# Weighting the gathered attention rows on ScalarE instead of VectorE in a graph network kernel

## The chip, the cores and the metric

The kernel runs on one core of one Trainium2 chip. The metric is the device time in microseconds of one execution.

## The reference

There are 12500 nodes with 64 features and 200000 edges, sorted by their target. The first layer is an attention over edges; the second (edge MLP, sum by target, node MLP) is not touched by the change.

```
h = relu(layernorm(x)) @ W
e = leaky_relu(s_src[src] + s_tgt[tgt], 0.2)
m = segment_max(e, tgt)
e_exp = exp(e - m[tgt])
h_prime = segment_sum(h[src] * (e_exp / denom[tgt]), tgt)
x = x + elu(h_prime)
```

The kernel divides once at a segment's end, so the attention phase sums `e_exp * h[src]` and, in a 65th column, `e_exp` alone.

## The kernel before

The attention phase is one block of five engine programs. Edges lie in 128 runs, one to a partition, of L = 1568 edges; a chunk is J = 16 edges of every partition, so there are C = 98 chunks. `in_turns` runs turn 0 unrolled and then a loop; a turn holds two chunks, b = 0 and 1, each with buffers of its own: `rows[b]` (16 gathered rows of 65 numbers per partition, a part of the tensor `work`), `sums[b]` (also in `work`), `idx[b]`, `expd[b]`, `expo[b]`, `tgt_e[b]`.

What each engine does for a chunk, in the order of its own program:

- **GpSimd (POOL).** It waits for `idx_ready[b]` and for `s_sums[b]` of the chunk that had this buffer before, then issues 16 indirect gathers (L256), each of one node row per partition into `rows[b]`.
- **ScalarE (ACT).** It waits for PE's transposes and copies them to `hot_t` (two CASTs, L555), signalling `s_tpc`; waits for `s_diff`, takes the exponential of `expd[b]` (128x32, L561) and signals `s_exp`; waits for the gathered rows and copies the indices of the chunk two ahead into `idx[b]` (L253, `stage`). The next thing in its program is L555 of the following chunk, which stands behind all of this.
- **VectorE (DVE).** It waits for PE's scores (`s_pick`) and picks the target's score of each edge (16 times L601), adds counts (L605), waits for the gathered rows, makes scores, running maximum and differences (L611 to L618, signal `s_diff`), builds the one-hot tensors of the chunk two ahead (`hot`, two L572), waits for `s_exp`, multiplies columns 0 to 63 of `rows[b]` by the weights in four instructions of four rows each (L625), waits for these, copies the weights into column 64 (L629) and the maximum into `sums` (L630), and runs the segmented sum, 16 dependent instructions (L633), after which `s_sums[b]` frees `rows[b]` and lets the store go. L633 of one row waits for that of the row before, by `V` and `Steps.link`.
- **TensorE (PE).** Transposes of the one-hot rows (L669), count matmuls (L674, these need `s_cntd` of the chunk before), and, after `s_tpc`, the score matmuls (L680, fp32, 32 records a chunk), signal `s_pick`.
- **SyncE (SP).** It stores `sums[b]` to `att_sums` (L692) when `s_sums[b]` has come.

So there is a loop through three engines: rows landed, L611 to L618, L561, L253, L555 of the next chunk, L680 of the next chunk, L601 of the next chunk, L611 of the next chunk. Beside it runs POOL's own row of gathers, two buffers deep.

After the last chunk come repairs of the runs' borders, a gather of the sums by node, then the edge and node stages.

Of the kernel before, what the change touches and what calls it, by code (L numbers as in the profile page):

```python
# [31 lines left out]
def in_turns(engine, n, turn):  # L32

    turn(0)
    with engine.Fori(1, n) as t:
        turn(t)
# [14 lines left out]
def freed(engine, sem, count):  # L51

    if not (isinstance(count, int) and count == 0):
        engine.wait_ge(sem, count)
# [7 lines left out]
def build(  # L62
# [34 lines left out]
    ALU, ACT, AX = mybir.AluOpType, mybir.ActivationFunctionType, mybir.AxisListType  # L97

    P = 128
    N, D = x.shape  # L100
    E = src.shape[0]
    HID = W1a.shape[1]
    J = 16
# [24 lines left out]
    with ctx:  # L128
        def sb(name, shape, dt=f32):
            return ctx.enter_context(nc.sbuf_tensor(name, shape, dt))  # L130

        def sem(name):
            return ctx.enter_context(nc.semaphore(name))

        def sems(name):
            return [sem(f"{name}{b}") for b in range(2)]
# [68 lines left out]
        expo = [sb(f"expo{b}", [P, 2, J]) for b in range(2)]  # L205
# [20 lines left out]
        def V(ins):  # L226

            dve_steps.link(nc.vector, ins)
# [7 lines left out]
        def cols(t, b, width, ahead=0):  # L236

            return bass.ds(t * (2 * width) + (b + ahead) * width, width)

        def turned(t, b, each):  # L240

            return t * each + b * each
# [8 lines left out]
        def stage(b, width, rows):  # L251

            nc.scalar.copy(idx[b][:, 0:width], rows).then_inc(idx_ready[b], 1)  # L253
# [37 lines left out]
        def wide(column, n, width):  # L291

            return column.unsqueeze(2).broadcast_to([P, n, width])
# [201 lines left out]
        s_diff, s_exp = sem("s_diff"), sem("s_exp")  # L495
        s_sums, s_sums_out = sems("s_sums"), sems("s_sums_out")
        s_hot = sems("s_hot")
        s_weighted = sems("s_weighted")
# [19 lines left out]
        def scores_of(j):  # L518

            return bank[2 + j // 4][:, (j % 4) * NC:(j % 4 + 1) * NC]  # L520

        rows = [work[:, b * J * WR:(b + 1) * J * WR].rearrange("p (j d) -> p j d", d=WR) for b in range(2)]
# [3 lines left out]
        with nc.Block() as blk:  # L526
# [13 lines left out]
            @blk.scalar  # L540
            def _(act):
                act.wait_ge(s_src, 48)
                for b in range(2):
                    stage(b, J, src_t[:, b * J:(b + 1) * J])
                act.wait_ge(s_wt, 2)
                nc.scalar.copy(w2a_t[:, :], bank[5][:, 0:P]).then_inc(s_wtc, 1)
                act.wait_ge(s_wp, 2)
                nc.scalar.copy(w_sum[:, :], bank[6][:, 0:HID])
                nc.scalar.copy(w1b_top[D:D + 1, :], bank[4][D:D + 1, 0:HID]).then_inc(s_wpc, 1)
                def turn(t):  # L550
                    for b in range(2):
                        act.wait_ge(s_tp[b], t + 1)
                        freed(act, s_pick[1 - b], turned(t, b, 1))
                        for k in range(2):
                            last = nc.scalar.copy(hot_t[:, k * J * P // 2:(k + 1) * J * P // 2], bank[k][:, :].bitcast(bf16))  # L555
                        last.then_inc(s_tpc[b], 1)
                        if b == 0 and isinstance(t, int):
                            act.wait_ge(s_same, 2)
                            nc.scalar.copy(same_bf[:, 1:L], same[:, 1:L]).then_inc(s_same, 1)
                        act.wait_ge(s_diff, t * 2 + (b + 1))  # L560
                        nc.scalar.activation(expo[b][:, :, :], expd[b][:, :, :], ACT.Exp).then_inc(s_exp, 1)  # L561
                        act.wait_ge(s_rows[b], t * (16 * J) + 16 * J)
                        stage(b, J, src_t[:, cols(t, b, J, 2)])

                in_turns(act, C // 2, turn)

            @blk.vector
            def _(dve):
                def hot(c, b):
                    columns = bass.ds(c * J, J)  # L570
                    for tile, number, width in ((hot_hi[b], dst_hi, P), (hot_lo[b], dst_lo, NC)):
                        last = nc.vector.tensor_tensor(  # L572
                            tile, count_ps[:, 0:width].unsqueeze(1).broadcast_to([P, J, width]),
                            wide(number[:, columns], J, width), ALU.is_equal)
                    last.then_inc(s_hot[b], 1)
# [20 lines left out]
                def turn(t, ahead=True):  # L596
                    dve_steps.enter(t, 2 * (5 + J - 1), 0 if isinstance(t, int) and t == 0 else 1)
                    for b in range(2):
                        dve.wait_ge(s_pick[b], t + 1)
                        for j in range(J):  # L600
                            last = nc.vector.tensor_tensor_reduce(picked[:, j, :], scores_of(j), hot_lo[b][:, j, :], 1.0,  # L601
                                                                  0.0, ALU.mult, ALU.add, accum_out=tgt_e[b][:, j:j + 1])
                        last.then_inc(s_picked[b], 1)
                        dve.wait_ge(s_cnt[b], t + 1)
                        nc.vector.tensor_tensor(counts[:, :], bank[6][:, 0:NC], counts[:, :], ALU.add).then_inc(s_cntd[b], 1)  # L605
                        dve.wait_ge(s_cntd[b], t + 1)
                        dve.wait_ge(s_picked[b], t + 1)
                        here = cols(t, b, J)
                        new_max = run_max[:, bass.ds(t * (2 * J) + (b * J + 1), J)]
                        dve.wait_ge(s_rows[b], t * (16 * J) + 16 * J)  # L610
                        V(nc.vector.tensor_tensor(score[:, 0, :], rows[b][:, :, D], tgt_e[b][:, :], ALU.add))  # L611
                        V(nc.vector.scalar_tensor_tensor(score[:, 1, :], score[:, 0, :], 0.2, score[:, 0, :],
                                                         ALU.mult, ALU.max))
                        V(nc.vector.tensor_tensor_scan(new_max, pen[:, here], score[:, 1, :],
                                                       run_max[:, bass.ds(t * (2 * J) + b * J, 1)], ALU.add, ALU.max))
                        V(nc.vector.tensor_tensor(score[:, 0, :], run_max[:, here], pen[:, here], ALU.add))
                        nc.vector.tensor_tensor(expd[b][:, 0, :], score[:, 0, :], new_max, ALU.subtract)
                        nc.vector.tensor_tensor(expd[b][:, 1, :], score[:, 1, :], new_max,  # L618
                                                ALU.subtract).then_inc(s_diff, 1)
                        if ahead:  # L620
                            hot(t * 2 + (b + 2), b)
                        freed(dve, s_sums_out[b], t * 16)
                        dve.wait_ge(s_exp, t * 2 + (b + 1))
                        for k in range(0, J, J // 4):
                            nc.vector.tensor_tensor(rows[b][:, k:k + J // 4, 0:D], rows[b][:, k:k + J // 4, 0:D],  # L625
                                                    wide(expo[b][:, 1, k:k + J // 4], J // 4, D),
                                                    ALU.mult).then_inc(s_weighted[b], 1)
                        dve.wait_ge(s_weighted[b], t * 4 + 4)
                        nc.vector.tensor_copy(rows[b][:, :, D], expo[b][:, 1, :])  # L629
                        V(nc.vector.tensor_copy(sums[b][:, :, WR], new_max))  # L630
                        for j in range(J):
                            last = sums[b][:, j - 1, 0:WR] if j else sums[1 - b][:, J - 1, 0:WR]
                            ins = nc.vector.scalar_tensor_tensor(sums[b][:, j, 0:WR], last, expo[b][:, 0, j:j + 1],  # L633
                                                                 rows[b][:, j, :], ALU.mult, ALU.add)
                            if j < J - 1:
                                V(ins)
                        ins.then_inc(s_sums[b], 1)
                        dve.wait_ge(s_sums[b], t + 1)
                turn(0)
                dve_steps.leave(1)  # L640

# [4 lines left out]
                with dve.Fori(1, C // 2 - 1) as t:  # L646
                    turn(t)
                turn(C // 2 - 1, ahead=False)
                dve_steps.leave(C // 2)

# [283 lines left out]
        scale, shift = norm[:, 4:5], norm[:, 5:6]  # L934
# [496 lines left out]
```

## Time and profile before

| | us |
|---|---|
| three runs, median (lowest to highest) | 5058.22 (5054.62 to 5059.9) |
| the profiled execution's own time | 5058.88 |
| its span | 5057.3 |
| mean granted TensorE clock | 0.668 of full |
| attention phase, by the trace | from about 65 to 2073 |

The profiled execution is 0.66 us above the median of the runs; its time is its span and 1.6 us around it. A row of the timeline gives start, length, engine, line, operation, and in brackets how long the engine sat idle before and what ended that.

### The profile page before, as it was taken

The numbers are of one execution on the slowest core, as the hardware profiler recorded it, in microseconds if no ns is written. First come the engines' busy times: TensorE is split into PE (matmuls) and PEld (weight loads), VectorE is DVE, ScalarE is ACT, GpSimd is POOL, SyncE is SP. The second block draws the span as 40 slices with busy tenths as digits, with TensorE's granted clock in tenths as the row PEclk, the third lists the DMA queues.
The fourth block names the chain that finished last, engine by engine and source line by source line (L and its number), as shares of the span: only waits on it lengthen the run. The fifth ranks groups of instructions, "written<-read, shape, count | busy, mean of one in ns | idle before, by whom it ended". The sixth has DMA issues, their size and how long they took to land. (4 is left out here: it accounts for less than half of the span.)

```text
span 5057.3 us, 48911 instructions
## 1 busy us (share of the span) xinstructions
PE 2368.0 (47%) x12038; PEld 1690.1 (33%) x12038; DVE 2535.7 (50%) x7536; ACT 1345.8 (27%) x2141; POOL 3271.7 (65%) x3445
## 2 busy tenths in 40 slices
PE   4444444444444444114444444444444444788757
PEld 3434333443434434103323323332223332222225
DVE  7777766777767776541111111111111114888864
ACT  3111111111111111113322223333222233666633
POOL 3777777777777777667777777777777774111153
PEclk8666666666666666557777777777777776555567
DMA  3222222222222222224454544444554444888842
GB/s 90 52 52 52 52 56 52 52 52 52 56 52 52 52 56 52 49 65 125 125 134 126 130 127 125 125 125 128 133 130 126 125 125 147 274 274 274 272 129 68
DMA packets 512846, 549.10 MB, mean 109 GB/s; under 512 B 291872, under 2 KB 392674, under 8 KB 500158
## 3 DMA queue, kind: packets, MB, share of 16 engines
q1 hardware_dynamic: 390158, 377.50, 24.7%
q0 software_dynamic: 122368, 171.39, 15.2%
q8 instruction: 5, 0.08, 0.0%
q14 instruction: 11, 0.09, 0.0%
q10 hardware_dynamic: 304, 0.03, 0.0%
HBM read 280.05 MB, written 268.62 MB: 108 GB/s over the span
## 5 line engine op out<-in xcount | busy, mean ns | idle before, releaser
L256 POOL DMA_INDIRECT work<-node_table,idx x1568 | 1498.3, 956 | 561.6 <-issue 485.7
L256 POOL DMA_INDIRECT big<-h_table,idx x1568 | 1483.0, 946 | 552.5 <-issue 527.0
L1084 DVE COPY work<-bank 128x512 f32<-128x512 f32 x196 | 126.3, 686 | 1650.8 <-PE bank L1003 1650.8
L680 PE MATMUL bank<-tgt_n,big 128*128 128x98 f32 x3136 | 616.0, 387 | 682.7 <-ACT big L555 682.7
L990 PE MATMUL bank<-ident,big 128*128 128x128 f32 x1568 | 327.9, 364 | 1265.8 <-DMA big<-h_table,idx 1265.8
L680 PEld LDWEIGHTS bank<-tgt_n,big 128*128 128x128 f32 x3136 | 599.7, 299 | 703.5 <-ACT big L555 703.5
L990 PEld LDWEIGHTS bank<-ident,big 128*128 128x128 f32 x1568 | 274.5, 196 | 1443.5 <-DMA big<-h_table,idx 729.2
L1037 ACT COPY big<-bank 128x512 f32<-128x512 f32 x392 | 236.8, 604 | 1192.5 <-PE bank L990 1187.3
L1219 DVE TENSOR_TENSOR_SCAN big<-bank,big 128x512 f32<-128x512 f32 x392 | 502.9, 1283 | 62.4 <-DVE big L1219 54.3
L996 PE MATMUL bank<-big,w1a 128*128 128x512 f32 x784 | 498.0, 722 | 0.0
L561 ACT ACTIVATE expo<-expd 128x32 f32<-128x32 f32 x98 | 22.5, 229 | 1759.7 <-DVE expd L618 1759.7
L633 DVE SCALAR_TENSOR_TENSOR work<-work,expo 128x65 f32<-128x65 f32 x1568 | 450.6, 287 | 55.5
L1042 ACT COPY big<-bank 128x512 f32<-128x512 f32 x392 | 402.1, 1026 | 231.0 <-PE bank L996 231.0
L1231 POOL DMA_DIRECT2D mlp_rows<-work x98 | 86.9, 887 | 513.7 <-ACT work L1163 484.8
L674 PE MATMUL bank<-big 128*128 128x98 bf16 x1568 | 136.2, 270 | 456.1 <-DVE counts L605 456.1
L1187 PE MATMUL bank<-ident,big 128*128 128x128 f32 x784 | 274.7, 453 | 112.6 <-DVE big L1219 112.6
L601 DVE CUSTOM_DVE_ANT_0 big<-bank,big 128x98 f32<-128x98 f32 x1568 | 288.9, 254 | 31.7 <-DVE work L633 27.1
L1153 ACT ACTIVATE big<-big,norm 128x512 f32<-128x512 f32 x392 | 286.9, 804 | 3.3 <-PEq L936 2.5
L674 PEld LDWEIGHTS bank<-big 128*128 128x128 bf16 x1568 | 115.8, 133 | 472.7 <-DVE counts L605 472.7
L1003 PEld LDWEIGHTS bank<-w1a,big 128*128 128x128 f32 x1568 | 227.1, 196 | 93.7 <-issue 93.7
L611 DVE TENSOR_TENSOR score<-work,tgt_e 128x16 f32<-128x16 f32 x98 | 18.7, 191 | 458.1 <-DMA work<-node_table,idx 458.1
L1003 PE MATMUL bank<-w1a,big 128*128 128x128 f32 x1568 | 242.5, 278 | 0.0
(217 smaller groups left out, 3032.0 us busy)
## 6 DMA issues: line engine op xcount, KB each, us to landing
z_store<-big SPq DMA_DIRECT2D x98, 1024.0 KB, 4.2
big<-z_store SPq DMA_DIRECT2D x196, 512.0 KB, 5.5
att_sums<-work SPq DMA_DIRECT2D x98, 528.0 KB, 2.8
mlp_rows<-work SPq DMA_DIRECT2D x98, 512.0 KB, 6.3
mlp_rows<-work POOLq DMA_DIRECT2D x98, 512.0 KB, 5.4
big<-in_edge_attr_dram SPq DMA_DIRECT2D x97, 512.0 KB
work<-node_table,idx POOLq DMA_INDIRECT x1568, 2.4
big<-h_table,idx POOLq DMA_INDIRECT x1568
```

The costliest lines, as they stand in the source:

```text
L256: nc.gpsimd.indirect_dma_start(tile, None, table_, bass.IndirectOffsetOnAxis(ap=idx[b][:, i:i + 1], axis=0)).then_inc(signal, 16)
L601: last = nc.vector.tensor_tensor_reduce(picked[:, j, :], scores_of(j), hot_lo[b][:, j, :], 1.0, 0.0, ALU.mult, ALU.add, accum_out=tgt_e[b] ...
L633: ins = nc.vector.scalar_tensor_tensor(sums[b][:, j, 0:WR], last, expo[b][:, 0, j:j + 1], rows[b][:, j, :], ALU.mult, ALU.add)
L674: last = nc.tensor.matmul(bank[6][:, 0:NC], hot_hi[b][:, j, :], hot_lo[b][:, j, :], start=j == 0, stop=j == J - 1)
L680: last = nc.tensor.matmul(scores_of(j), hot_t[:, j * P:(j + 1) * P], tgt_n[:, :], start=True, stop=True)
L990: last = nc.tensor.transpose(bank[q % 2][:, k * P:(k + 1) * P], edge_in[b][:, 4 * q + k, :], ident[:, :])
L996: nc.tensor.matmul(bank[2 + q][:, :], w1a[:, :], edge_t[b][:, q * B:(q + 1) * B], start=True, stop=True).then_inc(s_z[b], 1)
L1003: last = nc.tensor.matmul(bank[6 + q // 2][:, k * P:(k + 1) * P], edge_t[b][:, j * P:(j + 1) * P], w1a[:, :], start=True, stop=True)
L1042: nc.scalar.copy(z_sb[b].rearrange("f (p j) -> f j p", j=J)[:, 4 * q:4 * q + 4, :], bank[2 + q][:, :].rearrange("f (j p) -> f j p", p=P)). ...
L1153: nc.scalar.activation(z_act[b][:, q * B:(q + 1) * B], z_in[b][:, q * B:(q + 1) * B], ACT.Relu, bias=shift, scale=scale).then_inc(s_r[b], 1)
L1187: last = nc.tensor.transpose(bank[4 + b * QO + q][:, k * P:(k + 1) * P], odd, ident[:, :])
L1219: nc.vector.tensor_tensor_scan(z_sum[b][:, q * B:(q + 1) * B], bank[q][:, :], z_act[b][:, q * B:(q + 1) * B], last, ALU.mult, ALU.add).the ...
```

## The change

ScalarE, after staging the indices, multiplies the gathered rows by their weights, one row (128x64) per instruction with the weight column as the per-partition scale, 16 instructions a chunk, and signals `s_weighted[b]` at every fourth. VectorE no longer multiplies; it copies column 64 and the maximum first and then waits for `s_weighted[b]` ahead of rows 0, 4, 8 and 12 of the segmented sum.

```
                         stage(b, J, src_t[:, cols(t, b, J, 2)])
+                        act.wait_ge(s_exp, t * 2 + (b + 1))
+                        for j in range(J):
+                            last = nc.scalar.activation(rows[b][:, j, 0:D], rows[b][:, j, 0:D], ACT.Copy,
+                                                        scale=expo[b][:, 1, j:j + 1])
+                            if j % 4 == 3:
+                                last.then_inc(s_weighted[b], 1)
...
                         dve.wait_ge(s_exp, t * 2 + (b + 1))
-                        for k in range(0, J, J // 4):
-                            nc.vector.tensor_tensor(rows[b][:, k:k + J // 4, 0:D], rows[b][:, k:k + J // 4, 0:D],
-                                                    wide(expo[b][:, 1, k:k + J // 4], J // 4, D),
-                                                    ALU.mult).then_inc(s_weighted[b], 1)
-                        dve.wait_ge(s_weighted[b], t * 4 + 4)
                         nc.vector.tensor_copy(rows[b][:, :, D], expo[b][:, 1, :])
                         V(nc.vector.tensor_copy(sums[b][:, :, WR], new_max))
                         for j in range(J):
+                            if j % 4 == 0:
+                                dve.wait_ge(s_weighted[b], t * 4 + (j // 4 + 1))
```

## Rows read from the trace of the kernel before

**Rows 1.** The page: the span, and the gathers' group with its mean.

```profile
span 5057.3 us, 48911 instructions
...
L256 POOL DMA_INDIRECT work<-node_table,idx x1568 | 1498.3, 956 | 561.6 <-issue 485.7
```

**Rows 2.** Waits from 80 to 2050 us: total, times, longest.

```profile
POOL work L256 <- issue: 480.2, 1504, 2.0
...
DVE score L611 <- DMA work<-node_table,idx: 452.0, 97, 6.5
...
POOL work L256 <- DVE work L633: 13.7, 45, 0.3
```

**Rows 3.** The source view of L256 from 100 to 2000 us.

```profile
L256 POOL DMA_INDIRECT work<-node_table,idx x1494: 938/944/1301, 100.2 to 1999.8; - x187
```

**Rows 4.** Timeline of one chunk near 1010 us.

```profile
1006.03 0.25 DVE L611 TENSOR_TENSOR score<-work,tgt_e 128x16 f32<-128x16 f32 x1 [4.43 <-DMA work<-node_table,idx]
...
1007.55 0.23 ACT L561 ACTIVATE expo<-expd 128x32 f32<-128x32 f32 x1 [17.77 <-DVE expd L618]
...
1008.03 1.93 ACT L555 CAST big<-bank 128x1024 f32<-128x1024 bf16 x2
...
1010.01 5.51 PE L680 MATMUL bank<-tgt_n,big 128*128 128x98 f32 x32 [6.87 <-ACT big L555]
1011.05 0.94 POOL L256 DMA_INDIRECT work<-node_table,idx  x1 [0.30 <-issue]
1011.34 1.42 DVE L625 TENSOR_TENSOR work<-work,expo 128x256 f32<-128x256 f32 x4
1012.30 0.94 POOL L256 DMA_INDIRECT work<-node_table,idx  x1 [0.31 <-issue]
1012.79 0.18 DVE L629 COPY work<-expo 128x16 f32<-128x16 f32 x1
...
1013.29 5.13 DVE L633 SCALAR_TENSOR_TENSOR work<-work,expo 128x65 f32<-128x65 f32 x16
...
1019.00 0.26 DVE L601 CUSTOM_DVE_ANT_0 big<-bank,big 128x98 f32<-128x98 f32 x1 [0.58 <-DVE work L633]
...
1023.57 0.94 POOL L256 DMA_INDIRECT work<-node_table,idx  x1 [0.30 <-issue]
...
1025.95 0.18 DVE L611 TENSOR_TENSOR score<-work,tgt_e 128x16 f32<-128x16 f32 x1 [3.82 <-DMA work<-node_table,idx]
```

**Rows 5.** Timeline of the next chunk: multiplies, copy and the gathers beside them.

```profile
1031.17 1.42 DVE L625 TENSOR_TENSOR work<-work,expo 128x256 f32<-128x256 f32 x4
1032.30 1.11 POOL L256 DMA_INDIRECT work<-node_table,idx  x1 [0.30 <-issue]
1032.63 0.18 DVE L629 COPY work<-expo 128x16 f32<-128x16 f32 x1
...
1038.85 0.94 POOL L256 DMA_INDIRECT work<-node_table,idx  x1 [0.31 <-issue]
```

**Rows 6.** Timeline and groups: ScalarE instructions near the new one.

```profile
8.65 0.24 ACT L392 COPY w_ext<-w_in 64x64 f32<-64x64 f32 x1 [0.68 <-PE bank L360]
8.80 0.15 ACT L393 COPY w_ext<-bank 64x2 f32<-64x2 f32 x1
...
2079.60 0.40 ACT L824 ACTIVATE fix_w<-fix_x,fix 128x128 f32<-128x128 f32 x1 [13.82 <-DVE fix L746]
...
2080.57 0.27 ACT L827 COPY fix_t<-bank 128x128 f32<-128x128 f32 x1 [0.38 <-PE bank L816]
...
L561 ACT ACT_TABLE_LOAD x1 | 1.3, 1283 | 0.0
```

**Rows 7.** Timeline of the last chunk.

```profile
2065.79 1.43 DVE L625 TENSOR_TENSOR work<-work,expo 128x256 f32<-128x256 f32 x4 [0.36 <-ACT expo L561]
...
2067.55 5.13 DVE L633 SCALAR_TENSOR_TENSOR work<-work,expo 128x65 f32<-128x65 f32 x16
```

## The prediction

> **What bounds the kernel now.** The page first [rows 1]: the span is 5057.3 us, and the attention phase, which the edit touches, holds 1568 gathers at L256, busy 1498.3 us with 561.6 us idle, of which 485.7 us is "issue". That is 2060 us, about the length of the phase. Then the waits [rows 2]: between 80 and 2050 us POOL is idle 480.2 us by issue, 1504 times, 0.32 us each, and only 13.7 us in 45 pieces of at most 0.3 us is put down to VectorE, which is the size of an ordinary issue gap. POOL never waits for a buffer there. VectorE, by contrast, waits 452.0 us in 97 pieces, 4.7 us a chunk, for gathered rows to land. Last the timeline of one chunk [rows 4]: gathers start at 1011.05, 1012.30 and, nine further, 1023.57: one each 1.25 us, 16 of them 20.0 us a chunk, without a break. So the phase is POOL's queue of gathers, and the other three engines run inside its period with room to spare. A shorter VectorE program is worth nothing by itself.
>
> **VectorE, removed.** Four L625 take 1.42 us a chunk, 98 times, 139 us in all [rows 4, 5]. L629, L630 and L633 stand behind them and move up. The sum L633 would start near 1011.84 instead of 1013.29, ending at 1016.97 instead of 1018.42. POOL asks for that buffer at 1023.57 [rows 4], when the other buffer's 16 gathers are through, so it was already 5.2 us early and becomes 6.6 us early. Cost and gain: 0 us, covered by POOL's queue. SP's store goes 1.45 us earlier by the same shift; it adds no bytes, and nobody waits for it, so 0 us. Without that cover (POOL faster) the edit would be worth up to 1.42 x 98 = 139 us.
>
> **ScalarE, added.** 16 instructions of 128x64 with a per-partition scale. The trace has none of that form. From below: a 64x64 copy lasts 0.24 us and the next instruction starts 0.15 us after it, so they overlap by 0.09 us [rows 6]; 0.15 us is the low end. From above: a 128x128 ACTIVATE with a pointer operand lasts 0.40 us [rows 6]; twice the elements and no overlap, the high end. I take 0.25 us: the 0.24 us copy has the same free size, the pointer adds about 0.40 - 0.27 = 0.13 us against the 128x128 copy [rows 6], and the overlap takes 0.09 us back, giving 0.28, and the 0.13 holds a different function too, so a little less. Hence 16 x 0.25 = 4.0 us a chunk, between 2.4 and 6.4 us. The Trainium skill, "ScalarE: Activation LUTs", section on what ACT_TABLE_LOAD costs, gives 186 ns plus 0.833 ns an element plus 93 ns a pointer, less 93 ns back to back: an estimate of 239 ns each, 3.8 us a chunk, which would change nothing in the sum.
>
> **What queues behind it.** L555 of the next chunk. Now L561 starts at 1007.55, L555 at 1008.03, L680 runs 1010.01 to 1015.52, and L601, which needs it, starts only at 1019.00, because VectorE is busy until then: 3.48 us spare. Then L611 of the next chunk has waited 3.82 us for its rows [rows 4]. Together 7.3 us of cover in this loop, or 7.3 / 16 = 0.456 us for each new instruction. With 4.0 us added, L555 starts at 1012.0, L680 ends at 1019.5, L601 starts at 1019.5 instead of 1019.00, and L611 still waits about 3.3 us for the landing at 1025.95. At the high end, 6.4 us, 0.9 us is left. The gathers' own index staging (L253) stands ahead of the new work on ScalarE, so POOL's indices come as early as before. Cost: 0 us, covered by the loop's slack. L680 is stretched and shortened by the granted clock, which moves these margins by about a microsecond, not by three.
>
> **The new waits.** The added wait of ScalarE on `s_exp` is for its own instruction, done before L253: 0 us. The column groups are ready at about 1009.1, 1010.1, 1011.1 and 1012.1 us (starting at 1008.03, four at a time), while rows 0, 4, 8 and 12 of the sum come at 1011.8 and then each 1.28 us. None waits; at 0.40 us each the groups come at 1009.6 to 1014.4 and the sum reaches row 12 at 15.7: still none. Three waits more on VectorE, at nothing to 0.3 us each (the issue gap of rows 2, the nearest thing), are under 0.9 us against the 1.42 us taken away.
>
> **The port between VectorE and GpSimd.** The term that could matter is the gathers' own length. Their median is 944 ns [rows 3] and their mean 956 ns [rows 1]; 12 ns x 1568 = 18.8 us is all the stretching there is. Where it sits [rows 4, 5]: at 1012.79 the copy L629 starts 0.49 us into a gather of 0.94 us and the gather is not stretched; at 1032.63 it starts 0.33 us into one, which lasts 1.11 us, and from 1032.30 to 1038.85 five gathers with the sum beside them take 6.55 instead of 6.25 us: 0.30 us lost in that chunk. The multiplies do not do this: the gather of 1011.05 has L625 over it from 1011.34 and stays at 0.94 us [rows 4]. Such a loss follows from where the copies fall in a gather. The edit moves them to where L625 starts now, 0.29 us into a gather in the first chunk and 0.12 us in the second. The first is near the 0.33 us that stretched, the second is outside both. So the chunks swap roles: of the two chunks one loses now and, I judge, one after. Taken as 0 us, with bounds of -18.8 us (none is stretched) and, with every chunk losing 0.30 us, 29.4 - 18.8 = +10.6 us.
>
> The Trainium skill, "SBUF — State Buffer", section on SBUF's two separate sides, says that a VectorE instruction in a two-port mode, or with two SBUF inputs, holds the pair shared with GpSimd for its whole length and GpSimd blocks. By that rule removing L625, which has two SBUF inputs, would free POOL, and the first rival below would be the result; the trace agrees for the copy beside the 1.11 us gather, not for L625 beside the 0.94 us one.
>
> **The last chunk** is the one place where VectorE is on the path. Now L625 starts at 2065.79 and L633 at 2067.55 [rows 7]. After: the first group would start at about 2065.95 and be ready after 3 x 0.25 + 0.33 us, at 2067.0; the sum starts there, 0.5 us earlier, and later groups keep ahead of its 0.32 us a row. Between -1.4 us (the multiplies' whole length) and 0 us (at 0.40 us each).
>
> **Sum**, against the profiled execution's 5058.88 us, which is 0.66 us above the shown median: -0.5 + 0 + 0 = 5058.4 us; against the median 5057.7 us. I give 5058 us.
>
> **Rivals.** A measurement here can tell 0.2%, 10.1 us, from no change.
>
> *Gathers are stretched less.* With L625 gone and the copies 0.1 to 0.3 us into a gather, the copies may be over before the gather is touched. For: the second chunk's 0.12 us, and a stretch that grew from 0.49 (none) to 0.33 (0.17 us) says nothing of earlier places. Against: the 0.29 us ones, and the sum L633 stays beside five gathers a chunk whatever happens. Fully: 5058.4 - 18.8 = 5039.6 us. It takes over half of that to be told from no change. Chance 0.09.
>
> *Gathers are stretched more*, the slow side. Place: the gathers beside L629, L630 and L633; price up to 0.30 us a chunk in all 98 instead of in about half, or more if the sum's instructions fall worse. Full: 5069.0 us; it counts as slower from 0.103 us a chunk upward. For: 0.29 us is near the place that stretched. Against: the bound itself is barely over the threshold. Chance 0.06.
>
> *The loop through ScalarE becomes the bound.* From 0.456 us per new instruction. At 0.50 us: 8.0 - 7.3 = 0.7 us a chunk, 69 us, 5127 us. Against: no ScalarE row of this size is near it. Chance 0.03. Under it falls a table load in every chunk for the Copy function: two of 1.283 us would make 4.0 + 2.6 = 6.6 us, still under 7.3, and the trace has L561's load once [rows 6] though copies stand between the 98 exponentials.
>
> *The change does not do what it says*: the sum waits for ScalarE at each group, nothing is saved on VectorE. The time is again 5058 to 5059 us, as POOL sets it; chance 0.01, inside "same".
>
> **Numbers.** Forecast 0.81, with the last rival 0.82; less stretching 0.09, more 0.06, the loop 0.03. Faster 0.09, same 0.82, slower 0.09. The range takes in half of the relief on the low side and the whole extra stretching on the high side, 5047 to 5070 us; the loop's case and the fullest relief are left out.
>
> **What would show it.** Right: L256 still each 1.25 us with a median of 944 ns and issue as its only wait; 16 ScalarE instructions of 0.3 to 0.35 us that start 0.25 us apart; L555 about 4 us later after L561; L633 about 1.45 us earlier after L611; L611 still waiting some 3 us or more for DMA. Wrong: L601 waiting for PE for long and L611 no longer waiting for DMA (the loop binds), waits of POOL on L633 or on L253, or a mean of L256 off 956 ns by over 6 ns (the port).

## The result and the profile after

The changed kernel takes 5046.0 us (median of 15 runs, 5042.0 to 5049.9) against 5058.6 us before (15 runs, 5054.0 to 5062.7). The ratio is 0.9976, with a 95% interval of 0.9968 to 0.9984: 12 us faster, between 8 and 16. That is just over the 0.2% named ahead as the resolution, and 1 us under the low end of the range. The same kernel, run again beside other experiments, gave 5046.3 us and 0.9976 (0.9967 to 0.9986). The kernel before, run against itself, gave 1.0001 (0.9992 to 1.0010).

The page after: the span, the gathers, the segmented sum, VectorE's picks and the new ScalarE instructions.

```profile
span 5040.1 us, 50432 instructions
...
L256 POOL DMA_INDIRECT work<-node_table,idx x1568 | 1485.0, 947 | 562.4 <-issue 487.8
...
L636 DVE SCALAR_TENSOR_TENSOR work<-work,expo 128x65 f32<-128x65 f32 x1568 | 453.9, 289 | 75.0 <-ACT work L566 1.7
...
L607 DVE CUSTOM_DVE_ANT_0 big<-bank,big 128x98 f32<-128x98 f32 x1568 | 288.9, 255 | 298.5 <-PE bank L683 298.5
...
L566 ACT ACTIVATE work<-work,expo 128x64 f32<-128x64 f32 x1568 | 384.6, 334 | 0.0
```

The gathers' mean fell from 956 to 947 ns [rows 1]: 13.3 us less busy time, with the idle time beside it unchanged. VectorE lost 139 us of multiplies and ScalarE took 385 us, and neither shows in the time. The one queue that bounds the phase became shorter because its instructions did.

The waits after, from 80 to 2050 us (total, times, longest).

```profile
POOL work L256 <- issue: 485.7, 1521, 2.1
DVE score L617 <- DMA work<-node_table,idx: 305.6, 97, 5.4
DVE big L607 <- PE bank L683: 298.5, 97, 6.0
...
POOL work L256 <- DVE work L636: 11.9, 39, 0.3
DVE work L636 <- ACT work L566: 0.9, 1, 0.9
```

POOL still waits for nothing but issue [rows 2]. VectorE's wait for landed rows shrank from 4.7 to 3.15 us a chunk, and a new wait of 3.1 us for PE's scores stands ahead of the picks. The sum waited for ScalarE once.

One chunk after, in the timeline.

```profile
1021.86 0.23 ACT L561 ACTIVATE expo<-expd 128x32 f32<-128x32 f32 x1 [13.76 <-DVE expd L624]
...
1022.16 3.92 ACT L566 ACTIVATE work<-work,expo 128x64 f32<-128x64 f32 x16
...
1025.51 0.94 POOL L256 DMA_INDIRECT work<-node_table,idx  x1 [0.30 <-issue]
1025.64 0.17 DVE L630 COPY work<-expo 128x16 f32<-128x16 f32 x1
1025.71 0.17 DVE L631 COPY work<-run_max 128x16 f32 x1
1025.99 1.90 ACT L555 CAST big<-bank 128x1024 f32<-128x1024 bf16 x2
1026.03 5.50 DVE L636 SCALAR_TENSOR_TENSOR work<-work,expo 128x65 f32<-128x65 f32 x16
1026.76 0.94 POOL L256 DMA_INDIRECT work<-node_table,idx  x1 [0.30 <-issue]
```

Sixteen products take 3.92 us, 0.24 us apart though each lasts 0.334. L555 follows L561 by 4.1 us instead of 0.5 [rows 4]; over all chunks it is 4.11 us on average instead of 0.39. No gather beside copies or sum is longer than 0.95 us here.

The last chunk after.

```profile
2053.23 3.92 ACT L566 ACTIVATE work<-work,expo 128x64 f32<-128x64 f32 x16
2053.29 0.18 DVE L630 COPY work<-expo 128x16 f32<-128x16 f32 x1 [0.36 <-ACT expo L561]
...
2054.40 5.12 DVE L636 SCALAR_TENSOR_TENSOR work<-work,expo 128x65 f32<-128x65 f32 x16 [0.85 <-ACT work L566]
```

From the exponential's arrival at VectorE to the sum it is now 1.11 us (2053.29 to 2054.40), before 1.76 us [rows 7]: 0.65 us saved.

### The profile page after: what moved, and what is told of

It reads as the page before. It is cut to its first block and busy times, and to the rows that moved or that the text cites. A ratio compares the mean times of both kernels' runs of the same rounds, so it can differ in the third digit from the quotient of the medians.

```text
span 5040.1 us, 50432 instructions
## 1 busy us (share of the span) xinstructions
PE 2339.9 (46%) x12038; PEld 1665.6 (33%) x12038; DVE 2388.6 (47%) x7144; ACT 1716.3 (34%) x3709; POOL 3258.1 (65%) x3445
## 5 line engine op out<-in xcount | busy, mean ns | idle before, releaser
L256 POOL DMA_INDIRECT work<-node_table,idx x1568 | 1485.0, 947 | 562.4 <-issue 487.8
L256 POOL DMA_INDIRECT big<-h_table,idx x1568 | 1482.9, 946 | 549.0 <-issue 521.7
L993 PEld LDWEIGHTS bank<-ident,big 128*128 128x128 f32 x1568 | 272.8, 195 | 1441.7 <-DMA big<-h_table,idx 729.4
L561 ACT ACTIVATE expo<-expd 128x32 f32<-128x32 f32 x98 | 22.5, 229 | 1387.4 <-DVE expd L624 1387.4
L566 ACT ACTIVATE work<-work,expo 128x64 f32<-128x64 f32 x1568 | 384.6, 334 | 0.0
L1190 PEld LDWEIGHTS bank<-ident,big 128*128 128x128 f32 x784 | 122.7, 205 | 356.4 <-DVE big L1222 315.0
L1094 DVE BATCH_NORM_STATS2 work<-big 128x512 f32 (+1 forms) x384 | 236.3, 677 | 0.0
```

Of the source, the lines that this page charges most:

```text
L256: nc.gpsimd.indirect_dma_start(tile, None, table_, bass.IndirectOffsetOnAxis(ap=idx[b][:, i:i + 1], axis=0)).then_inc(signal, 16)
L566: last = nc.scalar.activation(rows[b][:, j, 0:D], rows[b][:, j, 0:D], ACT.Copy, scale=expo[b][:, 1, j:j + 1])
L993: last = nc.tensor.transpose(bank[q % 2][:, k * P:(k + 1) * P], edge_in[b][:, 4 * q + k, :], ident[:, :])
L1190: last = nc.tensor.transpose(bank[4 + b * QO + q][:, k * P:(k + 1) * P], odd, ident[:, :])
```

## The experiments

Three theories, named in the expectations: PLACE (the prediction's own: a gather is stretched by where the copies and the sum fall in it), MULTIPLY (the products with two SBUF operands do it) and CADENCE (the sum's pitch of four instructions to a gather does it, and the new waits break it). Each ratio is against the kernel before timed beside it. "Stretching" is the gathers' busy time above 1568 x 0.944 = 1480.2 us. In every trace, 4.2 to 4.5 us of it are six long gathers (1.3 to 2.2 us each, five of them among the first of the phase), which no edit changes.

| run | time, us | ratio to before (95%) | gathers' busy, us |
|---|---|---|---|
| before, twice | 5058.6; 5057.5 | 1; 1.0001 | 1498.3; 1491.5 |
| after, twice | 5046.0; 5046.3 | 0.9976; 0.9976 | 1485.0; 1485.7 |
| after, products with a PSUM operand added | 5048.3 | 0.9982 (0.9973 to 0.9991) | 1486.9 |
| after, products with two SBUF operands added | 5057.6 | 1.0002 (0.9993 to 1.0011) | 1491.7 |
| after, one wait, twice | 5059.1; 5061.7 | 1.0004; 1.0011 | 1490.3; 1489.0 |
| before, more waits, twice | 5056.3; 5055.8 | 0.9997; 1.0000 | 1492.2; 1491.1 |
| before, copies first | 5066.4 | 1.0018 (1.0009 to 1.0027) | 1504.2 |
| before, no multiplies | 5051.9 | 0.9987 (0.9978 to 0.9996) | 1488.0 |
| before, no multiplies, more waits | 5048.7 | 0.9983 (0.9974 to 0.9992) | 1485.6 |
| after, ScalarE's work twice | 5071.0 | 1.0029 (1.0020 to 1.0038) | 1486.8 |

**Products put back on VectorE, in two forms.** In the kernel after, ahead of the copies, with `X` once `count_ps` (PSUM) and once `ones` (SBUF):

```
+for k in range(0, J, J // 4):
+    nc.vector.tensor_tensor(h_sb[:, b * J + k:b * J + k + J // 4, 0:D],
+                            X[:, 0:D].unsqueeze(1).broadcast_to([P, J // 4, D]),
+                            wide(expo[b][:, 1, k:k + J // 4], J // 4, D), ALU.mult)
```

> The kernel after, with four VectorE products of 128x256 put where the removed multiplies stood, first operand from PSUM, result into an unused tile. Copies and sum go back to their old places in a gather, ScalarE stays as after. Theory PLACE (only where the copies fall in a gather counts): the gathers beside the copies are stretched again, about 7 us, near 5053 us, gathers' busy time about 1492 us. Theory MULTIPLY (products with two SBUF operands, and what follows them back to back, hold GpSimd out): no such instruction is there, so as after, 5046 us and 1485 to 1487 us.

> The same as the run with the PSUM operand, but the first operand of the four extra products is in SBUF. PLACE: the same result as with the PSUM operand, whatever that is. MULTIPLY: 5053 us, gathers' busy time up by some 7 us over after (about 1492 us), with gathers of 1.05 to 1.17 us beside the copies.

With the PSUM operand the time stayed near the kernel after, 5048.3 us; with the SBUF operand all of the gain was gone, 5057.6 us, 4.6 us more than MULTIPLY had said. The two were timed on the same chip and differ in one operand. PLACE fails: the copies stand behind the products in both. In the traces the gathers hold 4.8 us of the 9.3 us between the two (1491.7 against 1486.9); the edge stage's gathering is 3.6 us longer with the SBUF operand, but it differs by 5.4 us between the two traces of the kernel after, so where the rest of the 9.3 us lies is open. The timelines, PSUM operand first:

```profile
1025.17 1.41 DVE L631 TENSOR_TENSOR h_sb<-bank,expo 128x256 f32<-128x256 f32 x4
1026.29 0.94 POOL L256 DMA_INDIRECT work<-node_table,idx  x1 [0.30 <-issue]
1026.49 0.17 DVE L634 COPY work<-expo 128x16 f32<-128x16 f32 x1
```

and the SBUF operand:

```profile
136.24 1.42 DVE L631 TENSOR_TENSOR h_sb<-ones,expo 128x256 f32<-128x256 f32 x4
137.29 1.18 POOL L256 DMA_INDIRECT work<-node_table,idx  x1 [0.30 <-issue]
137.58 0.17 DVE L634 COPY work<-expo 128x16 f32<-128x16 f32 x1
```

In both the last product lies over the start of a gather (to 1026.58, 0.29 us into it; to 137.66, 0.37 us into it) and the copy starts 0.20 and 0.29 us into it. Only with two SBUF operands is the gather 1.18 us long. Its end, 138.47, comes 0.81 us after the last product's end. The same difference stands in the rows of before: L625 ends at 1032.59 and the stretched gather at 1033.41, 0.82 us later [rows 5]. In the other chunk L625 ends at 1012.76, 0.46 us into a gather that ends 0.48 us after it and is not stretched [rows 4].

The instruction records of the whole phase say the same. The gathers whose start lies in the fourth product (38 in the first trace of before, 8 in the second, 22 with the SBUF operand) end 0.812 to 0.819 us after it and last up to 1.18 us. With the PSUM operand there are 24 such gathers, and all last 0.94 to 0.95 us. Where the fourth product ends later in a gather, 0.42 to 0.60 us into it, the gather ends 0.48 to 0.49 us after the product, unless its own 0.944 us last longer. So an end at 0.46 us costs nothing (0.46 + 0.48 = 0.94), and one at 0.54 us costs 0.08 us. With the PSUM operand none of the gathers at those places is longer than 0.95 us. In all, the gathers that a fourth product ends in are stretched by 7.5 and 4.4 us in the two traces of before, by 5.5 us with the SBUF operand and by nothing with the PSUM operand.

**The copies ahead of the multiplies**, in the kernel before:

```
 dve.wait_ge(s_exp, t * 2 + (b + 1))
+nc.vector.tensor_copy(rows[b][:, :, D], expo[b][:, 1, :])
+V(nc.vector.tensor_copy(sums[b][:, :, WR], new_max))
 ...
-nc.vector.tensor_copy(rows[b][:, :, D], expo[b][:, 1, :])
-V(nc.vector.tensor_copy(sums[b][:, :, WR], new_max))
```

> The kernel before with the two copies ahead of the four multiplies, so the copies lie where they lie in the kernel after. PLACE: the stretching beside the copies goes, -7 us, 5050 us. MULTIPLY (a gather ends 0.817 us after the end of a multiply that lies over its start): the third multiply, pushed back by about 0.2 us, now lies over a gather's start in place of the fourth; gathers of 1.0 to 1.18 us stay, 5055 to 5059 us.

5066.4 us: PLACE fails again, with the copies exactly where the faster kernel has them, and the kernel is 9 us slower than before, more than MULTIPLY had said. The timeline of one chunk:

```profile
1034.48 0.17 DVE L624 COPY work<-expo 128x16 f32<-128x16 f32 x1
...
1034.76 1.43 DVE L627 TENSOR_TENSOR work<-work,expo 128x256 f32<-128x256 f32 x4
1035.63 1.05 POOL L256 DMA_INDIRECT work<-node_table,idx  x1 [0.30 <-issue]
1036.23 5.12 DVE L633 SCALAR_TENSOR_TENSOR work<-work,expo 128x65 f32<-128x65 f32 x16
1036.98 1.00 POOL L256 DMA_INDIRECT work<-node_table,idx  x1 [0.30 <-issue]
1038.28 0.98 POOL L256 DMA_INDIRECT work<-node_table,idx  x1 [0.30 <-issue]
1039.57 0.99 POOL L256 DMA_INDIRECT work<-node_table,idx  x1 [0.30 <-issue]
1040.86 0.98 POOL L256 DMA_INDIRECT work<-node_table,idx  x1 [0.31 <-issue]
```

The products stretch the first gather, and the sum, now directly behind them, keeps the next four at 0.98 to 1.00 us. A gather of 0.985 us and its 0.30 us of issue are 1.29 us, four times the sum's 0.32 us: once in step, each gather meets a sum instruction at the same place until the sum ends. This run has 293 gathers of 0.96 to 1.00 us, the first trace of before 170, which fits the time beyond what MULTIPLY had said.

The sum's instructions also read two SBUF tensors, `sums` and `rows`, and the distance is the products' distance again: in the first trace of before, 169 of the 170 gathers of 0.96 to 1.00 us end 0.81 to 0.82 us after the end of a sum instruction, while for those of 0.94 us beside the sum it lies anywhere from 0.68 to 0.98 us. So the sum seems to hold a gather as a product does. No run gave the sum an operand in PSUM, so that is read from the traces and not tested.

**One wait instead of four**, in the kernel after: `dve.wait_ge(s_weighted[b], t * 4 + 4)` ahead of the sum, and none inside it.

> The kernel after, but VectorE waits once for all four column groups ahead of row 0 of the sum, so the sum's 16 instructions run at their old pitch of 0.32 us without the skip at every fourth. Theory CADENCE (half of the gain is that the waits break the lock of the sum's pitch, four to a gather, on the gathers): stretches of 0.95 to 0.99 us come back, +4 to +9 us over after, near 5052 us. PLACE or MULTIPLY alone: as after, 5046 us.

> The kernel after with one wait ahead of the sum, a second time. CADENCE from the traces: 4.6 to 5.3 us more in the gathers and 2.8 us in the last chunk than the kernel after, 8 us, 5054 us; the first time the timed runs gave 13 us. Again 5059 us would mean that some 5 us of its loss lies elsewhere.

```profile
1007.09 0.17 DVE L630 COPY work<-expo 128x16 f32<-128x16 f32 x1
...
1007.59 5.13 DVE L635 SCALAR_TENSOR_TENSOR work<-work,expo 128x65 f32<-128x65 f32 x16 [0.26 <-ACT work L566]
1008.05 0.96 POOL L256 DMA_INDIRECT work<-node_table,idx  x1 [0.30 <-issue]
1009.32 0.99 POOL L256 DMA_INDIRECT work<-node_table,idx  x1 [0.30 <-issue]
1010.62 0.99 POOL L256 DMA_INDIRECT work<-node_table,idx  x1 [0.31 <-issue]
1011.91 0.99 POOL L256 DMA_INDIRECT work<-node_table,idx  x1 [0.30 <-issue]
...
2057.28 0.18 DVE L630 COPY work<-expo 128x16 f32<-128x16 f32 x1 [0.36 <-ACT expo L561]
...
2061.25 5.13 DVE L635 SCALAR_TENSOR_TENSOR work<-work,expo 128x65 f32<-128x65 f32 x16 [3.71 <-ACT work L566]
```

The whole gain is gone, twice, with no multiply on VectorE. Only a part of that lies where CADENCE has it. The step-keeping is back (0.96, 0.99, 0.99, 0.99 us): from its first gather to its last the attention phase takes 1990.0 and 1990.1 us, against 1984.7 and 1985.3 us in the kernel after, 5 us more. The last chunk is 3.97 - 1.11 = 2.86 us longer, as the sum waits there for all 16 products. The rest lies in later stages that the edit does not touch. From the last gather of the edge stage to the first gather of `mlp_rows` it is 611.0 and 611.9 us, against 606.1 and 606.5 us in the kernel after, and the gather of the sums by node takes 1.5 to 2 us more. Together that makes about 15 us, against 13 to 15 us by the timed medians. Why those stages are longer is open, and 5 us is all that speaks for CADENCE here.

Nor is it shown that the waits act by slowing the sum. In the kernel after they lengthen it in 47 of the 98 chunks, to between 5.35 and 5.52 us, and leave it at 5.12 to 5.16 us in the others. Yet those others are hardly stretched either: 0.7 and 1.1 us in 51 chunks, against 6.3 and 5.0 us in the 89 such chunks of this run. With one wait the sum also starts some 0.2 us later behind the copies, at another place in a gather, and no run separates the two.

**The waits alone**, in the kernel before: `if j % 4 == 0: dve.wait_ge(s_weighted[b], t * 4 + (j // 4 + 1))` in the sum's loop, met when reached.

> The kernel before with only the three further VectorE waits in the sum, all met when reached. CADENCE: the sum's share of the stretching (about 6.5 us) goes, to 5053 us, gathers' busy time near 1492 us, and the stretched gathers beside the copies stay. PLACE or MULTIPLY alone: nothing changes, 5058.6 us.

> The kernel before with the three further waits, a second time beside the run above: CADENCE says -4 to -6 us against before (5052 to 5054 us) and stretching of about 12 us where before has 18.1 us; the first time the trace showed 12.0 us but the timed runs only -1.2 us. No effect in time: 5057 us again.

Inconclusive in the first trace, which had 6 us less stretching, and then a miss: 0.9997 and 1.0000 in time. The waits lengthen the sum here too, in 47 chunks, and those chunks are not freer of stretching: they hold 4.2 of the 6.1 us beside the sum, and 2.9 of 4.2 us in the second trace. The second trace of the kernel before explains the 6 us.

> The kernel before, unchanged, against itself: a ratio of 1 within 0.0009, and a second trace of it. If the stretching is a property of the kernel, the gathers' busy time is 1496 to 1500 us again; if it varies from one execution to the next by some us, the single trace of before overstated what the edits take away.

```profile
L256 POOL DMA_INDIRECT work<-node_table,idx x1568 | 1491.5, 951 | 562.6 <-issue 477.8
```

The stretching of the very same kernel was 18.1 us in one execution and 11.3 us in the next. What differs is where VectorE's instructions fall in the gathers (38 gathers start in a fourth product in one, 8 in the other), so a single trace overstates or understates it by several microseconds. Beside multiplies, the waits do nothing that these runs resolve.

**No multiplies at all.** The four L625 and their wait are left out of the kernel before, so columns 0 to 63 are summed unweighted; a second kernel adds waits at rows 0, 4, 8 and 12 on `s_exp`, which has long come.

> The kernel before with the multiplies left out altogether: columns 0 to 63 of the rows are summed unweighted, ScalarE has no new work and VectorE no new waits. MULTIPLY: the loss beside the copies goes. With CADENCE as well, the sum at its old pitch keeps its stretches as in the run with one wait: gathers' busy time near 1490 us, about 5050 us. Without CADENCE: 1485 us and 5045 us. If ScalarE's 16 instructions had a part in the gain, it would be missing here.

> The kernel before with the multiplies left out (columns 0 to 63 are summed unweighted) and VectorE waiting at rows 0, 4, 8 and 12 of the sum on a semaphore that has long come. MULTIPLY and CADENCE together account for the whole gain: the stretching falls from the 7.8 us of the run without multiplies to the 4.8 to 5.5 us of the kernel after, gathers' busy time 1485 to 1486 us, time within 3 us of 5046 us less the 0.8 us that the last chunk saves by not waiting for ScalarE, so 5043 to 5049 us. If ScalarE's instructions themselves had a part, it stays above, near 5051 us.

5051.9 and 5048.7 us. By the ratios more than half of the gain (0.0013 and 0.0017 of 0.0024) is there without any ScalarE work, and in the gathers 1488.0 and 1485.6 us, against 1491.5 to 1498.3 before and 1485.0 to 1485.7 after. So nothing here asks for a part of ScalarE beyond taking the products away. The ratio of the second, 0.9983, is a little above the 0.9976 of the kernel after, inside both intervals.

The step from the first to the second goes the way CADENCE says, but it doesn't show it. The ratios' intervals overlap, and the same stage ahead of the `mlp_rows` gathers as in the one-wait kernel takes 611.0 us in the first trace and 606.0 us in the second, more than the whole 3.2 us. The waits don't lengthen the sum either: it takes 5.12 to 5.15 us in every chunk of both.

**ScalarE's work twice**, in the kernel after:

```
 for j in range(J):
+    nc.scalar.activation(h_sb[:, b * J + j, 0:D], rows[b][:, j, 0:D], ACT.Copy,
+                         scale=expo[b][:, 1, j:j + 1])
     last = nc.scalar.activation(rows[b][:, j, 0:D], rows[b][:, j, 0:D], ACT.Copy,
```

> The kernel after with each ScalarE product issued twice (the first into an unused tile): 3.9 us more a chunk. In the kernel after VectorE still waits 3.15 us a chunk for rows to land. LOOP (that wait is all the cover the loop has left): 3.9 - 3.15 = 0.8 us a chunk over it, 98 chunks, +75 us, near 5120 us, VectorE waiting for PE and hardly for DMA, GpSimd now waiting for buffers or indices. Rival (the wait is not the cover, the loop has more): 5046 us.

Its waits from 80 to 2050 us:

```profile
DVE big L609 <- PE bank L685: 601.4, 96, 7.3
...
POOL work L256 <- DVE work L638: 17.5, 25, 1.1
...
DVE score L619 <- DMA work<-node_table,idx: 1.9, 1, 1.9
```

The loop binds: VectorE waits 6.3 us a chunk for PE and only once for landed rows. The price was 25 us over the kernel after, not 75; the last chunk, where the sum waits for ScalarE, takes 2.8 us of it. The exponential is followed by L555 3.8 us later than in the kernel after, and at most 25 / 98 = 0.25 us a chunk of that showed, so the cover was about 3.6 us; the wait of 3.15 us was 0.4 us short of it. The score matmuls can account for the difference: by the instruction records their block took 5.86 us a chunk on average here, at a mean granted clock of 0.63, and 6.3 us at 0.58 in the kernel after.

## Why the prediction was wrong

- **What bounds the phase** was right: POOL's queue, in every kernel but the one with doubled ScalarE work.
- **VectorE removed, 0 us by the queue's cover**: right as far as the queue goes. The 1.45 us a chunk bought nothing as VectorE time; the longer wait for PE took it up.
- **ScalarE added**: 4.0 us a chunk predicted, 3.92 measured. The Trainium skill's estimate in "ScalarE: Activation LUTs" (section on what ACT_TABLE_LOAD costs), 239 ns each, was nearer still; the trace has 0.24 us from one to the next and 0.334 us for one.
- **The loop**: 7.3 us of cover predicted, 3.3 us of it left. Measured: 3.15 us of waiting left, 3.6 us of cover by the doubled run, so with the 3.7 us that the edit had already put in, 7.3 us in all. That it comes out alike is partly luck, as the score matmuls' block got shorter in the doubled run. The picks moved later by the wait for PE, as said.
- **The new waits**: none held the sum up, right. That they could lengthen the sum (by up to 0.4 us, in 47 of 98 chunks) and shift it against the gathers was not in the prediction.
- **The last chunk**: -0.5 us predicted, -0.65 measured.
- **The port, taken as 0 us, is the step that failed.** It measured about -10 us: the two traces of before have 1498.3 and 1491.5 us in gathers, those of after 1485.0 and 1485.7. Of that, 7.5 and 4.4 us before were stretching by the fourth products, and the rest beside the six long gathers, 6.4 and 2.7 us before against 0.6 and 1.3 us after, is mostly beside the sum. The reasoning went wrong at one row. "The multiplies do not do this: the gather of 1011.05 has L625 over it from 1011.34 and stays at 0.94 us" looked at the gather that the first product began in; the gather that began inside a fourth product was the one at 1032.30, in the next chunk, and it was the stretched one (L625 lies over it until 1032.59). The copy starting 0.33 us into it was a bystander. Two things that always come together, products and copies, were told apart by one example that did not separate them. With the blame on the copies, moving them looked neutral. The products' removal was the main part of the gain; the smaller part, less stretching beside the sum, was seen in the traces, and no experiment separated what caused it.
- The Trainium skill's rule weighed there, in "SBUF — State Buffer" (section on SBUF's two separate sides), that a VectorE instruction with two SBUF inputs holds out a GpSimd instruction that reads SBUF, was set aside and should have been followed. The prediction left out its condition, that the GpSimd instruction reads SBUF; a gather takes its indices from `idx`, which is in SBUF. The pair with PSUM and SBUF operands agrees with it, 5048.3 against 5057.6 us. The prediction's "the trace agrees for the copy" does not hold: beside products with a PSUM operand the same copy starts 0.20 us into a gather of 0.94 us. And the cost is far below the products' 139 us, 4.4 to 7.5 us: a gather is held only where a product lies over it early, or about 0.45 us into it.
- **The rivals.** "Gathers are stretched less" came true, at a chance of 0.09, but not for the reason given for it there, the copies' place in a gather; the reason that held is the one in the paragraph on the port. Its full price of 18.8 us was one trace's value, and 4.2 us of that are the six long gathers of every kernel. The prediction's own sign of being wrong at the port, a mean of L256 more than 6 ns off 956, was there: 947 and 948 ns. The other two did not occur in this change.

## What to carry to other kernels

Where one queue bounds a stage, look at the length of its own instructions, mean against median, before calling another engine's work free: here 139 us of VectorE work was worth nothing as time, and taking it away gave 10 us of shorter gathers. Tell suspects apart by an instruction that differs in one property, such as an operand in PSUM instead of SBUF, since neighbours in a program always overlap the same victims. And take more than one trace before pricing an effect that hangs on how two engines fall against each other: it differed by 7 us between two executions of the same kernel. Last, when an experiment's time is off what was expected, compare every stage: a third of the one-wait kernel's loss lay in a stage that its edit doesn't touch.

## What the runs showed of the hardware that was not expected

- A gather's GpSimd instruction that starts during the last of four VectorE products with two SBUF operands ends 0.81 to 0.82 us after that product; alone it lasts 0.944 us. If the product ends 0.42 to 0.60 us into the gather, the gather ends no sooner than 0.48 us after it. The same product with a PSUM operand leaves it at 0.94 to 0.95 us in both places.
- A chain of 0.32 us VectorE instructions with two SBUF operands can lock gathers to 1.29 us instead of 1.25 us for as long as it runs, with the same 0.81 to 0.82 us from an instruction's end to the gather's. What keeps the kernel after out of that step was not shown: its four waits lengthened the sum in half of the chunks only, and the gathers beside it stayed short in the other half too.
- Why a gather can be held at just these two places was read from the traces and not tested; nor was it settled why a later stage that no edit touches takes 5 us more in the one-wait kernel and in the one without multiplies.
